# First attention: values placed by transfers instead of selecting products and masked copies

### Which function is being tuned?

```python
q = _split_heads(_layernorm(x) @ Wq + bq)          # 64 x 16 x 128 x 8
k = _split_heads(ctx @ Wk + bk)                    # 64 x 16 x 77 x 8
v = _split_heads(ctx @ Wv + bv)
weights = softmax(einsum('bhqd,bhkd->bhqk', q, k) / sqrt(128))
o = einsum('bhqk,bhkd->bhqd', weights, v)          # heads joined again
x = x + o @ Wo + bo
```

### Which lines change?

The products with `rowsel`, the masked copies and `rowsel` itself are gone. `vals` and `vx` now have the eight (sequence, half) pairs of a group innermost, so that a head's eight value columns for all eight pairs are 64 floats in a row, 256 bytes. SyncE copies these from `vals` to their rows and columns of `vx`: one transfer a head, and one more for each of the four heads that cross a chunk, 12 a group, after the transfers of that group's queries and ahead of the loads of later groups. The zeros and the ones in `vx` are set once, as before. The product of probabilities and values reads its 72 columns of `vx` eight floats apart instead of next to each other. The copy to `vals` writes with the same step.

```diff
--- before
+++ after
@@ -65,11 +65,24 @@
     return c * 128 // KEYS
 
 
+def pieces_of_heads():
+
+    for h in range(HH):
+        at = h * KEYS
+        while at < (h + 1) * KEYS:
+            end = min((h + 1) * KEYS, (at // 128 + 1) * 128)
+            yield h, at // 128, at % 128, at - h * KEYS, end - at
+            at = end
+
+
+PIECES = len(list(pieces_of_heads()))
...
 for _name, _n in (("Wq0", D), ("Wk0", D), ("Wv0", D), ("Wo0", D), ("bq0", 1), ("bk0", 1), ("bv0", 1), ("bo0", D),
-                  ("ident", 128), ("kmask", 4), ("vmask", CH * SLOTS), ("rowsel", CH * 128),
+                  ("ident", 128), ("kmask", 4), ("vmask", CH * SLOTS),
...
         kbd = [sb(f"a_kbd{p}", [128, GB, QUADS, QK], F32R) for p in range(2)]
-        vals = sb("a_vals", [KEYS, GB, D + DH])
-        vx = [sb(f"a_vx{p}", [128, CH, GB * 2, VALUES + DH + 1]) for p in range(2)]
+        vals = sb("a_vals", [KEYS, HH * DH, GB * 2])
+        vx = [sb(f"a_vx{p}", [128, CH, VALUES + DH + 1, GB * 2]) for p in range(2)]
...
@@ -215,8 +226,7 @@
         k_four = sem("a_k_four")
         q_four = [sem(f"a_q_four{part}") for part in range(2)]
         kbd_done = sem("a_kbd_done")
-        v_done = sem("a_v_done")
-        v_kept = sem("a_v_kept")
+        v_in = sem("a_v_in")
...
@@ -286,6 +296,19 @@
                                          q_parts[p, r // 2][:, at:end].rearrange("(j i) c -> i j c", j=QUADS)
                                          ).then_inc(q_four[part], 16)
 
+                def spread_v(g, p):
+
+                    hold(sp, vals_kept, g + 1, passed)
+                    if later(g, 1):
+                        hold(sp, v_in, 16 * PIECES * g, passed)
+                    if later(g, 2):
+                        hold(sp, pv_done, UNITS * (g - 1), passed)
+                    else:
+                        sp.wait_ge(vx_clear, p + 1)
+                    for h, c, row, key, n in pieces_of_heads():
+                        sp.dma_start(vx[p][row:row + n, c, (DH + 1) * h:(DH + 1) * h + DH, :],
+                                     vals[key:key + n, DH * h:DH * h + DH, :]).then_inc(v_in, 16)
+
...
@@ -298,6 +321,7 @@
 
                     spread_k(g, p)
                     spread_q(g, p)
+                    spread_v(g, p)
...
@@ -391,9 +415,9 @@
                     dve.wait_ge(vx_clear, p + 1)
                     for c in range(CH):
                         at = (DH + 1) * first_head(c)
-                        ones = vx[p][:, c, :, at:at + SLOTS * (DH + 1)].rearrange("p n (s e) -> p n s e", e=DH + 1)
-                        nc.vector.tensor_copy(ones[:, :, :, DH], P("vmask")[:, c * SLOTS:(c + 1) * SLOTS].unsqueeze(1)
-                                              .to_broadcast([128, GB * 2, SLOTS])).then_inc(ones_set, 1)
+                        ones = vx[p][:, c, at:at + SLOTS * (DH + 1), :].rearrange("p (s e) n -> p s e n", e=DH + 1)
+                        nc.vector.tensor_copy(ones[:, :, DH, :], P("vmask")[:, c * SLOTS:(c + 1) * SLOTS].unsqueeze(2)
+                                              .to_broadcast([128, SLOTS, GB * 2])).then_inc(ones_set, 1)
...
@@ -413,18 +437,6 @@
                         dve.wait_ge(xn_done, GB * g)
                     nc.vector.scalar_tensor_tensor(offset[:], mv[:, :, 0], -1.0, rstd[:], ALU.mult, ALU.mult
                                                    ).then_inc(offset_done, 1)
-
-                def keep_values(g, p, part, bank=psM):
-                    dve.wait_ge(v_done, 3 * g + part + 1)
-                    if later(g, 2) and part == 0:
-                        dve.wait_ge(pv_done, UNITS * (g - 1))
-                    for k, c in enumerate(range(2 * part, min(2 * part + 2, CH))):
-                        at = (DH + 1) * first_head(c)
-                        nc.vector.tensor_tensor(
-                            vx[p][:, c, :, at:at + SLOTS * (DH + 1)].rearrange("p n (s e) -> p n s e", e=DH + 1)[:, :, :, 0:DH],
-                            bank[:, k * 192:(k + 1) * 192].rearrange("p (n s e) -> p n s e", s=SLOTS, e=DH),
-                            P("vmask")[:, c * SLOTS:(c + 1) * SLOTS].unsqueeze(1).unsqueeze(3)
-                            .to_broadcast([128, GB * 2, SLOTS, DH]), ALU.mult).then_inc(v_kept, 1)
...
-                for part in range(3):
-                    keep_values(0, 0, part, early[part])
...
                     for u in range(UNITS):
-                        if prev and u == 0:
-                            keep_values(g, p, 2)
                         if nxt and u == 1:
                             rest_of_keys(g + 1)
                         if nxt and u == (3 if prev else 4):
                             rest_of_queries(g + 1)
-                        if nxt and u >= UNITS - 2:
-                            keep_values(g + 1, 1 - p, u - UNITS + 2)
                         if u < UNITS - 2:
                             shift(g, u + 2)
...
@@ -586,8 +592,9 @@
                 def keep_vals(g):
                     act.wait_ge(vals_done, g + 1)
                     if later(g, 1):
-                        act.wait_ge(v_done, 3 * g)
-                    nc.scalar.copy(vals[:, :, 0:D], psM[0:KEYS, :].rearrange("p (b d) -> p b d", d=D)).then_inc(vals_kept, 1)
+                        act.wait_ge(v_in, 16 * PIECES * g)
+                    nc.scalar.copy(vals[:].rearrange("p r n -> p n r"),
+                                   psM[0:KEYS, :].rearrange("p (n r) -> p n r", r=HH * DH)).then_inc(vals_kept, 1)
...
                 def keys(g, p, again, bank=psM):
                     pe.wait_ge(ctx_in[p], 16 * (again + 1))
                     if later(g, 1):
-                        pe.wait_ge(v_kept, CH * g)
+                        pe.wait_ge(vals_kept, g)
                     mm(bank[:, 0:GB * KEYS], P("Wk0"), ctx[:, p], start=True, stop=True).then_inc(k_done, 1)
...
-                def values(g, part, bank=psM):
-
-                    pe.wait_ge(vals_kept, g + 1)
-                    if part and later(g, 1):
-                        pe.wait_ge(v_kept, CH * g + 2 * part)
-                    for k, c in enumerate(range(2 * part, min(2 * part + 2, CH))):
-                        at, width = DH * first_head(c), SLOTS * DH
-                        cols = bank[:, k * 192:(k + 1) * 192].rearrange("p (b a e) -> p b a e", b=GB, a=2)
-                        rows_of_c = P("rowsel")[0:KEYS, c * 128:(c + 1) * 128]
-                        if at + width <= D // 2:
-                            last = mm(cols, rows_of_c, vals[:, :, 0:D].rearrange("k b (a r) -> k b a r", a=2)[:, :, :, at:at + width],
-                                      start=True, stop=True)
-                            continue
-                        for half in range(2):
-                            last = mm(cols[:, :, half, :], rows_of_c, vals[:, :, D // 2 * half + at:D // 2 * half + at + width],
-                                      start=True, stop=True)
-                    last.then_inc(v_done, 1)
...
@@ -730,12 +719,12 @@
                     pe.wait_ge(pT_kept, n + 1)
                     if half == 0:
                         if b == 0:
-                            pe.wait_ge(v_kept, CH * g + CH)
+                            pe.wait_ge(v_in, 16 * PIECES * g + 16 * PIECES)
                         if later(n, 1):
                             pe.wait_ge(o_done, GB * g + b)
                     for c in range(CH):
                         last = mm(psO[:, half * 128:half * 128 + VALUES], probsT[u % 2][:, c * 128:(c + 1) * 128],
-                                  vx[p][:, c, 2 * b + half, 0:VALUES], start=c == 0, stop=c == CH - 1)
+                                  vx[p][:, c, 0:VALUES, 2 * b + half], start=c == 0, stop=c == CH - 1)
                     last.then_inc(pv_done, 1)
...
-                pe.wait_ge(consts, 5)
-                for part in range(3):
-                    values(0, part, early[part])
+                pe.wait_ge(consts, 4)
                 pe.wait_ge(kl_done, 1)
                 scores(0, 0, 0)
                 pe.wait_ge(ql_done, 1)
-                pe.wait_ge(v_kept, CH)
...
                         if nxt and u == 4:
                             if prev:
                                 pe.wait_ge(x_done, g)
                             project_values(g + 1, 1 - p)
-                        if nxt and u >= 5:
-                            values(g + 1, u - 5)
...
-    rowsel = np.zeros((128, CH, 128), np.float32)
-    rowsel[:KEYS] = (f.T % KEYS)[None] == np.arange(KEYS)[:, None, None]
     km = ((np.arange(128)[:, None] // DH) % 4 == np.arange(4)[None, :]).astype(np.float32)
-    return vm.reshape(128, -1), rowsel.reshape(128, -1), km
...
```

More of the change, by code:

```diff
@@ L185, in attention0 @@
         psM = ps("a_psM", [128, 512])
-        early = (psS[1][:, 0], psS[1][:, 1], psO)
         x_in = [sem(f"a_x_in{p}") for p in range(2)]
@@ L320, in _ @@
                     sp.wait_ge(q_four[part], 64 * G)
+                sp.wait_ge(v_in, 16 * PIECES * G)
             @block.gpsimd
```

(15 more changed lines are left out.)

### What does the profiler show before the change?

How to read it: one execution, slowest core, us unless ns; L and a number is a source line. 1 busy time by engine, 2 the same in 40 slices (tenths; PEclk the granted TensorE clock), 3 DMA queues, 4 the chain that set the end, 5 groups by cost and what they waited for, 6 DMA issues and landing times. The chain is left out here.

```text
span 1046.2 us, 23811 instructions
## 1 busy us (share of the span) xinstructions
PE 909.7 (87%) x6274; PEld 805.4 (77%) x6274; DVE 674.3 (64%) x2310; ACT 547.4 (52%) x1116; POOL 619.4 (59%) x495
## 2 busy tenths in 40 slices
PE   3899999999999996999788888873199999999992
PEld 2898999999989995999455555553199999999992
DVE  3987888888888886774567666765344444444541
ACT  2666666666666654555235444542155555555550
POOL 4644445554444534442136776777558888888876
PEclk8799999999999996999668777975599999999996
DMA  7444454553445404000112222221335555555553
GB/s 215 117 115 113 124 141 130 146 132 112 124 125 135 126 12 182 0 0 1 62 33 73 73 78 73 75 77 56 98 49 70 71 71 71 69 71 72 69 67 28
DMA packets 105129, 90.50 MB, mean 87 GB/s; under 512 B 11425, under 2 KB 97442, under 8 KB 104930
## 3 DMA queue, kind: packets, MB, share of 16 engines
q1 hardware_dynamic: 80002, 71.43, 24.8%
q0 software_dynamic: 24960, 18.11, 12.7%
q10 hardware_dynamic: 128, 0.53, 0.2%
HBM read 54.44 MB, written 37.85 MB: 88 GB/s over the span
## 5 line engine op out<-in xcount | busy, mean ns | idle before, releaser
L1746 POOL DMA_INDIRECT out<-d_y,d_numbers x144 | 226.6, 1574 | 61.2 <-issue 34.7
L348 POOL TENSOR_TENSOR a_kbd<-a_kfour,par 128x1232 fp32r<-128x1232 f32 x64 | 143.2, 2270 | 61.1 <-DMA a_kfour<-k_parts 58.1
L737 PEld LDWEIGHTS a_psO<-a_vx,a_probsT 128*128 128x128 f32 x1280 | 156.1, 194 | 16.4 <-issue 11.6
L737 PE MATMUL a_psO<-a_vx,a_probsT 128*128 128x72 f32 x1280 | 161.0, 273 | 5.8 <-DVE a_o L466 5.8
L1812 ACT ACTIVATE d_hT<-d_psU,d_w 128x256 f32<-128x256 f32 x288 | 130.5, 474 | 66.8 <-PE d_psU L1852 62.5
L1861 PEld LDWEIGHTS d_psY<-d_w,d_hT 128*128 128x128 f32 x1152 | 150.9, 192 | 7.3
L1270 POOL DMA_INDIRECT rows<-c_drow,c_slot x128 | 124.4, 972 | 52.7 <-issue 34.6
L1861 PE MATMUL d_psY<-d_w,d_hT 128*128 128x128 f32 x1152 | 151.5, 275 | 0.0
L1852 PE MATMUL d_psU<-d_xT,d_w 128*128 128x256 f32 x576 | 149.9, 384 | 0.9 <-ACT d_xT L1806 0.9
L597 ACT ACTIVATE a_probs<-a_shifted 128x616 f32<-128x616 f32 x128 | 91.3, 714 | 47.0 <-DVE a_shifted L454 46.7
L450 DVE TENSOR_REDUCE a_most<-a_psS 128x8 f32<-128x616 f32 x128 | 101.2, 791 | 18.6 <-PE a_psS L712 18.3
(11 more groups left out here) (207 smaller groups left out, 1575.9 us busy)
## 6 DMA issues: line engine op xcount, KB each, us to landing
a_qfour<-q_parts SPq DMA_DIRECT2D x128, 128.0 KB, 2.8
a_kfour<-k_parts SPq DMA_DIRECT2D x64, 154.0 KB, 3.1
d_xt<-rows SPq DMA_DIRECT2D x72, 130.0 KB, 2.3
W<-weights SPq DMA_DIRECT2D x8, 578.0 KB, 7.4
X<-x_in SPq DMA_DIRECT2D x16, 256.0 KB, 3.1
q_parts<-a_qh SPq DMA_DIRECT2D x16, 256.0 KB, 3.5
q_parts<-a_ql SPq DMA_DIRECT2D x16, 256.0 KB, 2.9
out<-X SPq DMA_DIRECT2D x16, 256.0 KB
```

The lines of the kernel that those rows point to most:

```text
L348: nc.gpsimd.tensor_tensor(kbd[p][:, b].rearrange("p j (h k) -> p j h k", k=KEYS), k4[:, :, b * KEYS:(b + 1) * KEYS].unsqueeze(2).to_broadc ...
L737: last = mm(psO[:, half * 128:half * 128 + VALUES], probsT[u % 2][:, c * 128:(c + 1) * 128], vx[p][:, c, 2 * b + half, 0:VALUES], start=c ...
L1746: nc.gpsimd.indirect_dma_start(out, bass.IndirectOffsetOnAxis(ap=numbers[k][:, j:j + 1].bitcast(U32), axis=0), y[k][:, j, :], None, comput ...
```

### What were the times without the change?

| what | before |
|---|---|
| three runs, us | 1048.87, 1041.12, 1047.87 (median 1047.87) |
| profiled execution, us / span of its profile, us | 1047.92 / 1046.2 |
| busy in the whole span | PE 87%, weight load 77%, DVE 64%, ACT 52%, POOL 59% |
| busy PE in the first 16 of 40 slices, tenths (the first attention fills 14 to 15 of them) | 3899999999999996 |
| granted TensorE clock in the same slices, tenths | 8799999999999996 |
| median from issue to landing: queries back to SBUF (`a_qfour`, 128 KB) | 2.8 us |
| median from issue to landing: keys back to SBUF (`a_kfour`, 154 KB) | 3.1 us |

### Faster or slower?

Change in run time: +5.1%.

The kernel with the change takes 1100.02 us (median of four runs, 1097.40 to 1102.22) against 1046.84 us for the kernel before: a ratio of 1.0512, 95% interval 1.0471 to 1.0553. It is 53 us slower, where 20 us less had been forecast.

A forecast was written before the change was run, and what follows sets the result against it. TensorE was taken to bound the first attention. Removed products, 1.9 us a group (28 us), less waits of 0.5 to 0.9 us a group, gave net 1.0 to 1.5, about 20 us in all: 1028 us, range 1014 to 1058.

The forecast's parts named there:

- the price of an issue: SyncE's queue, first attention: twelve more issues at 0.455 us each keep SyncE until about 236 us.
- when the last values land: First attention: last values land near 238.8 us; the product needing them moves from 239.5 to 237.6 us.
- Both waits of TensorE that were forecast: First attention: TensorE waits for next queries and for last values, together 0.5 to 0.9 us a group, not their sum.
- the selecting products: TensorE, first attention: runs of 0.86, the same again and 0.63 us go; 1.9 us a group, 28 us for 15.
- The strongest way to the other side: Values product: 72-column spread read at half rate costs 42 us, kernel ends near 1062; slower by over 1% given 0.18.
- at the start: Kernel start: the parameters' first load shrinks, saving perhaps 1 us.
- queries land just in time: First attention: fourth query issue about 228.2 us, landing 2.8 us, scores at 231.06; TensorE waits up to 0.8 us.

### Why was the prediction wrong?

**The main cause: SyncE's queue became the bound.** The twelve value transfers hold the queue for 9.3 us a group. The queue had 7.7 us of idle time a group, in which it waited for the next keys; the rest of its round is issues and two waits for its own transfers to land. So its round grew past TensorE's, and the period of a group went from 22.63 to 25.97 us: 22.63 - 7.7 + 9.3 = 24.2 us by the issues alone, and part of the rest is that the queue waits longer for its keys to land (2.6 us a group instead of 1.8). That the queue is the cause is shown three times. With twelve transfers of the same rows and bytes added to the kernel before, to a tile nobody reads, the time rose from 1047 to 1093 us. With the same rows added from DRAM, whose issues take 4.19 us a group, it stayed at 1045 us (one run), so it is the queue's time and not what the transfers move. With the transfers of all but the first two of the 16 groups left out of the changed kernel it fell from 1100 to 1057 us.

**The step that failed first: the price of an issue.** The prediction took 0.455 us for each of the twelve from the queries' transfers, which come from DRAM, 5.5 us in all. An issue with both ends in SBUF took 0.54 to 0.85 us here, and from one to the next it was 0.78 us on the mean, 9.3 us for twelve. With the same rows read from DRAM twelve issues took 4.19 us and the added transfers cost nothing (1044.95 us against 1045.97, one run each). In that run the queue still waited 40.4 / 13 = 3.1 us a group for the new keys, so by an estimate the 5.5 us that were forecast would have fitted too.

**The step that was left out: the queue as a loop.** The prediction asked when the last values land, 238.8 us, and put that against the product that needs them. It did not ask what stands behind the values in the same queue: the loads, the next keys out, their way back, the next queries. Once the idle time ahead of the keys was used up, all of these came late, and so the next group's values did too. A delay that is one group's wait in the sum is a longer period for all. Both waits of TensorE that were forecast, 0.5 to 0.9 us a group together, are there, and are longer: 9.7 us for the queries and 12.4 for the values in about twelve groups (60 to 370 us), 1.8 us a group.

These waits are less than the 3.3 us that a group takes longer. TensorE's idle time rose by 1.4 us a group (0.71 to 2.14) and its busy time by 1.9 us (21.92 to 23.83), although the selecting products are gone: the read eight floats apart and a lower clock stretch its work. Neither sets the period, as the next parts show.

**The strongest way to the other side was not the cause.** The prediction named the product's read of its 72 columns eight floats apart, which it supposed at half rate, for 42 us and a time of 1062 us. The read is slower: ten products take 1.49 us instead of 1.23, 0.026 us an instruction where 0.035 was supposed. But with the read next to each other and the transfers kept, the kernel took 1104 us, at a period of 25.84 us instead of 25.97, and TensorE's idle time rose from 2.1 to 3.0 us a group. Only with the transfers of all but the first two groups left out does the read show, in 1057 against 1045 us.

The Trainium skill, in "Advanced Engine Details and Errata", section "SBUF Cachelines", says that SBUF has lines of 16 bytes and that there is a penalty when each access falls on a different line. The trace agrees at the one step that was run: at a step of 32 bytes the products' read costs 0.26 us in a run of ten, and ScalarE's copy to `vals`, which writes with that step, went from 0.58 to 1.10 us.

**The gain was over-counted too.** The prediction put the selecting products at 1.9 us of TensorE a group, 28 us in all, and took 0.5 to 0.9 us of new waits a group from it, for a gain of 1.0 to 1.5 us. With the products gone, the read next to each other and no transfers after group 1, TensorE's busy time fell by 1.29 us a group, 0.51 us of idle time came back, part of it for queries that land just in time (6.1 us of waits between 60 and 370 us, before 1.9), and about 4 us were lost at the start, where 1 us had been hoped for: a gain of 0.78 us a group and 1045 us, no measurable gain in the whole. The forecast that queries land just in time held.

**The clock.** The granted clock was at its upper level, 1.00 (2.4 GHz), from 66 to 350 us before. After the change it was at the lower level (1.2 GHz) in six stretches of 3.4 to 13.6 us there, 0.92 on the mean. Each began right after TensorE had waited 1.39 to 2.15 us for queries or values, though not every such wait was followed by one. The lower clock is not what sets the period. Six of the thirteen rounds from one `a_kfour` to the next ran at 1.00 throughout; they took 23.62 to 27.72 us, 25.74 on the mean, where all thirteen take 25.97. This is one of them (the view is that of the busy times above):

```profile
201.32:226.85 25.53, 22.50 (x166) 20.80 (x166) 17.83 (x36) 15.24 (x26) 11.41 (x7) 1.00 0.44 121
```

With the read next to each other the two rounds at 1.00 took 27.76 and 25.66 us, and the two at 0.74, the lowest, 26.76 and 25.91: at full clock too the faster read shortened nothing.

### What carries over to other kernels?

Before work is moved to a queue of transfers, go once round that queue in the trace: its idle time in a period is the most that may be added, and less where the queue waits for its own transfers. Here 4.19 us of issues beside 7.7 us of idle time cost nothing, and 7.52 us already cost 24 us (one run each). Everything behind the new transfers is late by what does not fit. Take the price of an issue from rows with the same kinds of ends: here 0.35 us from DRAM and 0.54 to 0.85 us from SBUF to SBUF, with little regard to the size (a single row of 256 bytes still took 0.54). Many small transfers are paid in issues, not in bytes: the share of the transfer engines did not rise while the kernel lost 53 us.

### What did the hardware show that was not expected?

The issue time follows the amount little: in the changed kernel an issue of 77 rows took 0.77 to 0.85 us, one of 76 rows 0.66, one of 26 rows 0.80 and one of a single row 0.54. The source decides more: the same twelve transfers took 4.19 us from DRAM and 9.33 us from SBUF, and twelve of 64 rows each, from SBUF, 7.52 us.
